# Sorting a graph's edges: by scattered records, and by one-hot products

## The chip, the cores and the metric

One core of a Trainium2 chip. The metric is the device time of one execution in microseconds (us), as the median of several runs. The engines are TensorE (PE in the profile, its weight loads PEld), VectorE (DVE), ScalarE (ACT), GpSimd (POOL) and SyncE (SP, which only issues transfers). SBUF is the memory on the core, DRAM the one outside it.

## The reference, cut to what matters

Four graph layers are applied one after the other to 3125 nodes with 128 features; all four use the same 50,000 edges `src -> dst`, each with a row of `edge_attr_256` and two weights. Segment sums run over `dst` or over `src`, and the second layer needs both directions.

```python
edge_index = jnp.stack([src, dst])
h = jnp.maximum(_layernorm(x, axis=-1), 0.0)
x = x + _L0_gnn_ref(h, edge_index, edge_weight1, ...)   # attention over dst, two layers
h = jnp.maximum(_layernorm(x, axis=-1), 0.0)
x = x + _L1_gnn_ref(h, edge_index, ...)                 # sums over dst and over src
h = jnp.maximum(_layernorm(x, axis=-1), 0.0)
x = x + _L2_gnn_ref(h, edge_attr_256, edge_index, ...)  # softmax over both ends
h = jnp.maximum(_layernorm(x, axis=-1), 0.0)
x = x + _L3_gnn_ref(h, edge_index, edge_weight, ...)    # weighted mean over dst
```

## The kernel before, in words

Nodes lie in NT = 25 tiles of P = 128. Before any layer the kernel brings the edges into an order by target tile ("D") and a second order by source tile ("S"). An order has T = 416 columns of 128 slots (50,000 edges and the padding of each tile). Then it counts how often each pair of nodes is joined. Work is cut into phases, and between two phases all engines meet. The phases up to the first attention pass are:

- `sort_by_target`. The edges are loaded as 128 x 392 keys. DVE marks, for each of the 25 tiles, which edges fall into it (`match`, L310); PE turns the marks into running counts (L359, L360); DVE turns these into slots (a scan, L321, and a predicated copy, L324, for each tile). The slot gives each edge an address in the DRAM array `records`. POOL sends the records there: one indirect transfer for each of the 392 columns (`scatter`, L287), 128 records of 32 bytes at a time. Meanwhile DVE and PE count edges per node (`match_low`, L344, and `count_nodes`, L369). At the end SP reads the records back as `recD`.
- `sort_by_source`. It starts from `recD` and does the same for 416 columns, with a second array of records. 70 of its scatters are issued in the ranking phase; the list `SCATTERED` puts 86 others into the phases that `meanwhile` runs (loading `x`, layer norm `ln0`, the first layer's matmul `gatAl`, and so on). The phase `sortSz` issues the remaining 260 and reads the records back.
- `list_items` (phases `itemsa`, `itemsb`), DVE work with a few matmuls, makes 1024 work items from the S order.
- `count_pairs` (phase `pairs`), 256 groups of four items. For each, DVE makes one-hot matrices (L838), PE multiplies them (L851 to L853), ACT copies the sums out (L865), and the sums are stored to DRAM by SP and POOL (L805). POOL also fetches rows for the first attention pass (`heads`, L164), four gathers for each of 36 groups of columns, which are spread over the 256 groups of items.

What POOL issues goes out in the program's order, so a scatter, a gather and a store wait for each other on its queue.

Of the kernel before, what the change touches and what calls it, by code (L numbers as in the profile page):

```python
# [13 lines left out]
dt = mybir.dt  # L14
F32, I32, BF16 = dt.float32, dt.int32, dt.bfloat16
# [87 lines left out]
def constants(nc, C):  # L103

    with Phase(nc, "cst") as ph:
# [4 lines left out]
        def _(pool):  # L110
# [16 lines left out]
            link(nc.gpsimd.tensor_tensor(C.after16[:], C.ones[:], C.before[:], ALU.subtract))  # L127
# [68 lines left out]
class HeadFetch(AttrFetch):  # L196
# [5 lines left out]
    def index(self, n, t):  # L202
        return self.C.rec["D"][:, t, 0:1].bitcast(I32)
# [9 lines left out]
NI = 1024  # L213
LANES = 4
# [11 lines left out]

class Sorter:

    def __init__(self, nc, ph, brief, C, side, ncol, rec, ntile, count, rec_dram):
        self.nc, self.C, self.ncol = nc, C, ncol  # L230
        self.rec, self.ntile, self.count, self.rec_dram = rec, ntile, count, rec_dram

        self.addr = ph.sb("addr" + side, [P, ncol], I32)
        self.r = ph.sb("r" + side, [P, ncol, RW])

        def sb(name, shape, d=F32):
            return brief.sb(name + side, shape, d)

        self.zero = sb("zero", [P, ncol])
        self.bucketf = sb("bucketf", [P, ncol])  # L240
        self.locf = sb("locf", [P, ncol])
        self.ohb = sb("ohb", [P, NT, ncol], BF16)
        self.low = sb("low", [P, 2, CB, P], BF16)
        self.cum = sb("cum", [P, ncol + 1])
        self.tmp = sb("tmp", [P, ncol])
        self.slot = sb("slot", [P, ncol])
        self.sloti = sb("sloti", [P, ncol], I32)
        self.part = sb("part", [P, ncol], I32)
        self.nta = sb("nta", [P, T])
        self.tot = sb("tot", [P, NT])  # L250
        self.toti = sb("toti", [P, NT], I32)
        self.first = sb("first", [P, NT])
        self.tiles = sb("tiles", [P, NT])
        self.first128 = sb("first128", [P, NT])
        self.p_w = [brief.ps(f"p_w{side}{q}", [P, 512]) for q in range(4)]
        self.p_tot = brief.ps("p_tot" + side, [P, NT])
        self.junk = sb("junk", [P, 2, ncol], BF16)
        self.totalled, self.summed_up = ph.sem("totalled" + side), ph.sem("summed_up" + side)
# [12 lines left out]
    def records_in(self, sp):  # L271
        for u in range(AHEAD):
            sp.wait_ge(self.scattered[u], 16 * sum(c // CB % AHEAD == u for c in range(self.ncol)))
# [2322 lines left out]
```

## Time and profile before

| | us |
|---|---|
| median of 3 runs | 5995.4 (5993.9 to 5996.3) |
| profiled execution | 6003.95 |
| its span, first to last instruction | 6002.4 |
| POOL busy | 3521.1 |
| DVE busy | 3305.0 |
| PE busy | 3288.9 |
| ACT busy | 1043.7 |

Busy time is summed over the span, whose stages have different limits. The first phases, up to the first attention pass, take 1868.8 us of it; what follows is not touched by the change. "Idle before" in a row is how long the engine stood still ahead of its instructions, and the arrow names what ended that.

### The profile page before, as it was taken

To read this page: it belongs to the slowest core of one execution; us is meant where nothing else is said; L and a number is where in the kernel's file an instruction comes from. 1 tells how busy PE (TensorE), PEld (TensorE's weight loads), DVE (VectorE), ACT (ScalarE), POOL (GpSimd) and SP (SyncE) were. 2 spreads that over 40 slices of the span, in tenths; PEclk is the share of its full clock that TensorE was granted. 3 is DMA by queue.
4 is the path that set the end of the run, shared out by engine and by line. 5 is a ranking of instruction groups with operands and counts; after the bars stand their busy time and mean duration, and the time that the engine had idled before them with its cause. 6 is when DMAs were issued, how large, how long until landed. Compare 5 with 4: busy or idle time off the path is not lost. (4 is left out here: it accounts for less than half of the span.)

```text
span 6002.4 us, 79776 instructions
## 1 busy us (share of the span) xinstructions
PE 3288.9 (55%) x20872; PEld 2491.4 (42%) x20873; DVE 3305.0 (55%) x10663; ACT 1043.7 (17%) x3076; POOL 3521.1 (59%) x4441
## 2 busy tenths in 40 slices
PE   2000210004776883466638968968967878853443
PEld 1000010003554762355525645645656777742333
DVE  8000741017556995677767347347367878864444
ACT  0000000003662110111100000000005666620000
POOL 4777277754897874577602723723724767606775
PEclk9999655557996555555558978978989999975555
DMA  7000000003666773444427857848814656612222
GB/s 313 3 3 3 26 17 15 3 14 100 205 209 210 227 215 82 96 101 102 77 47 154 193 105 152 195 103 154 195 51 108 167 152 169 159 28 53 53 53 46
DMA packets 938901, 653.73 MB, mean 109 GB/s; under 512 B 602162, under 2 KB 834236, under 8 KB 934588
## 3 DMA queue, kind: packets, MB, share of 16 engines
q1 hardware_dynamic: 808892, 399.37, 26.4%
q0 software_dynamic: 129664, 250.33, 16.6%
q8 instruction: 147, 2.41, 0.2%
q14 instruction: 198, 1.62, 0.1%
HBM read 440.85 MB, written 208.61 MB: 108 GB/s over the span
## 5 line engine op out<-in xcount | busy, mean ns | idle before, releaser
L287 POOL DMA_INDIRECT recordsS<-sortS_rS,sortS_addrS x416 | 441.5, 1061 | 247.9 <-issue 124.3
L890 POOL DMA_INDIRECT fild_g<-table,fild_ring x416 | 395.4, 950 | 266.3 <-ACT fild_ring L904 139.9
L890 POOL DMA_INDIRECT gatBp_g<-table_head,gatBp_ring x416 | 413.1, 993 | 231.4 <-issue 124.9
L287 POOL DMA_INDIRECT recordsD<-sortD_rD,sortD_addrD x392 | 401.1, 1023 | 183.4 <-issue 119.1
L954 PE MATMUL fild_ps<-fild_g,fild_oh 128*128 128x128 f32 x832 | 213.2, 438 | 352.0 <-DMA fild_g<-table,fild_ring 225.9
L865 ACT CAST pairs_blk<-pairs_p_b 128x512 f16<-128x512 f32 x512 | 286.2, 587 | 644.7 <-PE pairs_p_b L853 564.7
L164 POOL DMA_INDIRECT gcn0e_held_source<-in_edge_attr,recD x180 | 176.4, 980 | 320.1 <-POOLq L86 265.6
L164 POOL DMA_INDIRECT gatAp_held_heads_late<-table_heads,recD x272 | 289.2, 1063 | 96.1 <-issue 82.5
L954 PEld LDWEIGHTS fild_ps<-fild_g,fild_oh 128*128 128x128 f32 x832 | 185.2, 328 | 379.8 <-DVE fild_oh L1005 251.6
L838 DVE TENSOR_TENSOR pairs_oh<-iota,graph_keys 128x1536 bf16<-128x1536 bf16 x256 | 245.2, 959 | 171.0 <-PE pairs_p_b L853 161.7
L851 PE MATMUL pairs_p_b<-pairs_blk,pairs_oh 128*128 128x256 f16 x1024 | 269.0, 290 | 116.7 <-ACT pairs_blk L865 105.2
L164 POOL DMA_INDIRECT gcn1e_held_source<-in_edge_attr,recD x180 | 176.5, 981 | 241.8 <-POOLq L86 187.3
L1017 DVE TENSOR_TENSOR fil_agg<-fil_agg,fild_ps 128x128 f32 x416 | 119.5, 287 | 295.1 <-PE fild_ps L954 249.8
L805 POOL DMA_DIRECT2D pairs<-pairs_blk x384 | 204.9, 542 | 97.2 <-ACT pairs_blk L865 96.2
L446 DVE COPY sortD_loct<-sortD_p_tr 128x128 f32<-128x128 f32 (+1 forms) x4 | 1.1, 280 | 458.2 <-PE sortD_p_tr L460 458.2
L460 PE MATMUL sortD_p_tr<-ident,recD 128*128 128x128 f32 (+1 forms) x4 | 1.1, 432 | 457.2 <-DMA recD<-recordsD 457.2
L852 PE MATMUL pairs_p_b<-pairs_oh 128*128 128x128 bf16 x1024 | 236.5, 231 | 0.0
L853 PE MATMUL pairs_p_b<-pairs_oh 128*128 128x128 bf16 x1024 | 236.4, 231 | 0.0
L1315 POOL COPY attD_hts<-att_ht 128x128 f32 x416 | 104.5, 292 | 221.3 <-POOLq L86 155.7
L954 PE MATMUL gatAp_ps<-gatAp_msg,gatAp_oh 128*128 128x136 f32 x832 | 226.9, 454 | 0.0
L954 PE MATMUL gatBp_ps<-gatBp_msg,gatBp_oh 128*128 128x129 f32 x832 | 217.4, 442 | 0.1
L600 PE MATMUL itemsa_p_tr<-ident,itemsa_loc 128*128 128x128 f32 (+1 forms) x4 | 1.1, 431 | 394.3 <-DVE items_n L583 394.3
(710 smaller groups left out, 10006.8 us busy)
## 6 DMA issues: line engine op xcount, KB each, us to landing
gcnw_strip<-pairs SPq DMA_DIRECT2D x150, 800.0 KB, 6.4
pairs<-sortD_blank SPq DMA_DIRECT2D x27, 1600.0 KB, 38.3
pairs<-pairs_blk SPq DMA_DIRECT2D x640, 64.0 KB
gatAp_g<-head_rows SPq DMA_DIRECT2D x104, 272.0 KB, 2.8
gatAp_rowb<-loc SPq DMA_DIRECT2D x104, 256.0 KB
gatBp_rowb<-loc SPq DMA_DIRECT2D x104, 256.0 KB
attD_g<-attrD SPq DMA_DIRECT2D x104, 256.0 KB, 4.3
attS_g<-attrS SPq DMA_DIRECT2D x104, 256.0 KB, 4.3
```

The source lines that it names most:

```text
L164: pool.indirect_dma_start(self.held[:, slot, q, :], None, self.table, bass.IndirectOffsetOnAxis(ap=self.index(n, n % NG * G + q), axis=0)) ...
L287: pool.indirect_dma_start(self.rec_dram, bass.IndirectOffsetOnAxis(ap=self.addr[:, c:c + 1], axis=0), self.r[:, c, :], None, bounds_check= ...
L805: eng.dma_start(rows, blk[:, g % KB, q, :]).then_inc(stored[q][g % KB], 16)
L838: nc.vector.tensor_tensor(oh[:, g % OH].rearrange("p s q (a b) -> p (s q) a b", b=2), iota, key, ALU.is_equal).then_inc(matched, 1)
L851: nc.tensor.matmul(at, keep, blk[:, (g - 1) % KB, q, :], start=True, stop=False)
L852: nc.tensor.matmul(at[:, 0:P], src, dst, start=False, stop=False)
L853: last = nc.tensor.matmul(at[:, P:2 * P], dst, src, start=False, stop=True)
L865: nc.scalar.copy(blk[:, g % KB, 2 * h:2 * h + 2, :], p_b[g % 2][:, 2 * h:2 * h + 2, :]).then_inc(kept[h], 1)
L890: pool.indirect_dma_start(rows(u, k), None, table, bass.IndirectOffsetOnAxis(ap=ring[:, u, k:k + 1], axis=0)).then_inc(gathered[u], 16)
L954: last = nc.tensor.matmul(at(k), oh[:, k, :], rows[:, k, :], start=True, stop=True)
L1017: nc.vector.tensor_tensor(here, here, ps[u][:, s, 0:W], ALU.add).then_inc(acc_set, 1)
L1315: last = nc.gpsimd.tensor_copy(hts[:, u % 2, k, :], ht[:, bass.ds(nt[k], 1), :].squeeze(1))
```

## The change

Both sorts run in one phase, `sort_edges`, on DVE, PE and ACT, and neither reads records back. Each edge's word is cut into three fields that fit a two-byte number: the other node's number, the lower 12 bits of the edge's number, and a packed third. The edges lie in 396 columns for D and 420 for S, cut into six chunks. For a batch of up to 14 columns (`route`) DVE makes a one-hot matrix of each edge's partition (`ohp`) and of its tile column in the chunk (`ohq`), multiplies `ohp` by two of the fields, and ACT by the third (`weigh_third`, one instruction for each column); PE sums `ohq` x fields over the chunk's columns (`route_pe`, a 128x384 matmul for each column). ACT copies a chunk's sums out, and PE puts the chunk into its place in the order.

Ranking is changed too: the running counts are no longer scanned on DVE. A matmul counts each tile's edges per column, one scan on 96 partitions gives the start of all tiles, a second matmul adds the start to the running count, and a predicated copy takes the slot.

The records in DRAM are still wanted for D alone (`recD` feeds later phases), so POOL still scatters 391 columns. `Sorted.scatter` issues 235 of them in `sort_edges`, 136 in the six phases after it, and the last 20 in `count_pairs`, two for each of its first ten groups; there POOL also reads the records back. The 416 scatters of S are gone.

`x` and the first layer's weights are loaded in `sort_edges`. The counts of edges per node move into `count_pairs`: DVE makes two one-hot matrices for a batch of 14 columns (`match_low`), PE multiplies them, at every fourth group from the eighth on (60 batches). The terms of the edges' weights (`edge_terms`) move there as well, behind group 60. `list_items` also stores the D order's node numbers.

```diff
-        return self.C.rec["D"][:, t, 0:1].bitcast(I32)
+        return self.C.head_index[:, t:t + 1]
...
+CH = {"D": 66, "S": 70}
+CHUNKS = 6
+NCOL = {side: CH[side] * CHUNKS for side in "DS"}
+NMAX = max(NCOL.values())
+EDGE_COLUMNS = EC + 1
...
+def batches(side):
+    return [(c, min(CB, (c // CH[side] + 1) * CH[side] - c), c // CH[side])
+            for chunk in range(CHUNKS) for c in range(chunk * CH[side], (chunk + 1) * CH[side], CB)]
...
+    def match_buckets(self):
+        W, n = self.W, self.n
+        for b in range(NT):
+            self.nc.vector.tensor_scalar(W.ohb[:, b, 0:n], W.bucket[:, 0:n], float(b), None,
+                                         ALU.is_equal).then_inc(self.oh_made, 1)
...
+        for b in range(NT):
+            dve.wait_ge(self.ranked, b + 1)
+            nc.vector.copy_predicated(W.v[:, 0:n], W.ohb[:, b, 0:n].bitcast(dt.uint16),
+                                      W.p_w[b % 4][:, 0:n]).then_inc(self.taken, 1)
+            dve.wait_ge(self.taken, b + 1)
...
+    def route(self, V, dve):
+        nc, C, W = self.nc, self.C, self.W
+        for i, (c0, k, chunk) in enumerate(self.batches):
+            if i >= 2:
+                dve.wait_ge(self.moved, i - 1)
+            iota = C.iota16[:].rearrange("p (a b) -> p a b", b=2).unsqueeze(1).to_broadcast([P, k, HALF, 2])
+            def halves(v):
+                return v.rearrange("p k (a b) -> p k a b", b=2)
+            def spread(v):
+                return v[:, c0:c0 + k, :].unsqueeze(2).to_broadcast([P, k, HALF, 2])
+            ohp, ohq = W.ohp[:, i % 2, 0:k, :], W.ohq[:, i % 2, 0:k, :]
+            nc.vector.tensor_tensor(halves(ohp), iota, spread(W.partk[:]), ALU.is_equal).then_inc(self.ohp_made, 1)
+            nc.vector.tensor_tensor(halves(ohq), iota, spread(W.qk[:]), ALU.is_equal).then_inc(self.ohq_made, 1)
+            dve.wait_ge(self.ohp_made, i + 1)
+            for f in range(2):
+                nc.vector.tensor_tensor(halves(W.prod[:, i % 2, 0:k, f, :]), halves(ohp), spread(W.xk[:, f]),
+                                        ALU.mult).then_inc(self.weighed, 1)
+            if i == 0:
+                self.tables(V, dve)
+        dve.wait_ge(self.placed, CHUNKS)
...
+            act.wait_ge(self.ohp_made, i + 1)
+            for j in range(k):
+                last = nc.scalar.activation(W.prod[:, i % 2, j, 2, :], W.ohp[:, i % 2, j, :], ACT.Copy,
+                                            scale=W.x3[:, c0 + j:c0 + j + 1])
+            last.then_inc(self.third, 1)
...
+        for b in range(NT):
+            nc.tensor.matmul(W.p_w[b % 4][:, 0:n], W.sel[0:Q3, b, :], W.base[0:Q3, 0:n], start=False,
+                             stop=True).then_inc(self.ranked, 1)
+            if b + 4 < NT:
+                pe.wait_ge(self.taken, b + 1)
+                nc.tensor.matmul(W.p_w[b % 4][:, 0:n], C.before16[:], W.ohb[:, b + 4, 0:n], start=True, stop=False)
...
+        for i, (c0, k, chunk) in enumerate(self.batches):
+            pe.wait_ge(self.ohq_made, i + 1)
+            pe.wait_ge(self.weighed, 2 * i + 2)
...
+            for j in range(k):
+                last = nc.tensor.matmul(W.p_w[chunk % 2][:, 0:FIELDS * P], W.ohq[:, i % 2, j, :],
+                                        W.prod[:, i % 2, j].rearrange("p f m -> p (f m)"),
+                                        start=(c0 + j == chunk * self.ch), stop=(c0 + j == (chunk + 1) * self.ch - 1))
+            last.then_inc(self.moved, 1)
...
+    def scatter(self, pool, count):
...
+        columns = range(self.done, min(self.done + count, EDGE_COLUMNS))
...
+    def records_in(self, pool):
+        for u in range(AHEAD):
+            pool.wait_ge(self.scattered[u], 16 * sum(c // CB % AHEAD == u for c in range(EDGE_COLUMNS)))
+        pool.dma_start(self.C.rec["D"][:].rearrange("p t w -> p (t w)"),
+                       self.records.rearrange("(p t) w -> p (t w)", p=P)).then_inc(self.rec_loaded, 16)
...
+            G.scatter(pool, SCATTERED["sort"])
...
+        @block.scalar
+        def _(act):
+            D.weigh_third(act)
+            S.weigh_third(act)
...
+            pe.wait_ge(consts, 1)
+            D.rank_pe(pe)
+            D.route_pe(pe)
+            S.rank_pe(pe)
+            S.route_pe(pe)
...
+            D.match_buckets()
...
+            D.rank(V, dve)
+            D.keys(V)
...
+            v.tensor_copy(G.addr[:], W.f[0][:, 0:m]).then_inc(G.addr_ready, 1)
+            D.route(V, dve)
...
+            V.link(v.tensor_copy(C.head_index[:], f[0][:, t]))
...
+            V.ts(G.loc["D"][:], f[1][:, t], -1.0, ALU.add)
...
+            S.match_buckets()
...
+            S.rank(V, dve)
+            S.keys(V)
+            S.route(V, dve)
...
+            V.link(v.tensor_copy(C.index["S"], f[0][:, t]))
...
-SCATTERED = (("ranks", 70), ("in", 12), ("norm", 14), ("a", 8), ("linear", 30), ("b", 8), ("save", 14))
...
+SCATTERED = {"sort": 235, "norm": 15, "linear": 28, "b": 11, "save": 6, "itemsa": 14, "itemsb": 62}
...
+        counts = [(s, t, min(CB, T - t)) for s in range(2) for t in range(0, T, CB)]
+        COUNT_FROM, COUNT_EVERY, TERMS_AT = 8, 4, 60
...
             def fetch(g):
+                if G.done < EDGE_COLUMNS:
+                    G.scatter(pool, 2)
+                    if G.done == EDGE_COLUMNS:
+                        G.records_in(pool)
...
+            def match_low(n):
+                side, t, k = counts[n]
+                if n >= 2:
+                    dve.wait_ge(counted, n - 1)
+                for out, width, key in ((low, P, lock), (bucket, BW, bucketk)):
+                    last = nc.vector.tensor_tensor(
+                        out[:, n % 2, 0:k, :].rearrange("p k (a b) -> p k a b", b=2),
+                        C.iota16[:, 0:width].rearrange("p (a b) -> p a b", b=2).unsqueeze(1).to_broadcast([P, k, width // 2, 2]),
+                        key[side][:, t:t + k, :].unsqueeze(2).to_broadcast([P, k, width // 2, 2]), ALU.is_equal)
+                    last.then_inc(low_ready, 1)
...
+                if counts_at(g) is not None:
+                    match_low(counts_at(g))
+                if g == TERMS_AT:
+                    dve.wait_ge(G.rec_loaded, 16)
+                    edge_terms(V, C, R, G.loc["D"][:], 8)
+            dve.wait_ge(counted, len(counts))
+            for k, side in enumerate("DS"):
+                V.link(nc.vector.tensor_copy(C.cnt[side][:], p_cnt[k][:]))
 
         @block.tensor
         def _(pe):
@@ -853,6 +1112,14 @@
                     last = nc.tensor.matmul(at[:, P:2 * P], dst, src, start=False, stop=True)
...
+                    side, t, k = counts[n]
+                    pe.wait_ge(low_ready, 2 * n + 2)
+                    for j in range(k):
+                        last = nc.tensor.matmul(p_cnt[side][:], low[:, n % 2, j, :], bucket[:, n % 2, j, 0:NT],
+                                                start=(t + j == 0), stop=(t + j == T - 1))
+                    last.then_inc(counted, 1)
 
...
-            R = GatRows(top, 8, g("Wskip1"), h)
-            def meanwhile(scatter):
-                load_nodes(nc, a, x, scatter("in"))
+            C.pairs_cleared = top.sem("pairs_cleared")
...
+                C.tile_iota = graph.sb("tile_iota", [P, T])
+                G = Sorted(nc, graph, C, records)
+                flat = [v[:].rearrange("p a b -> p (a b)") for v in (h, R.stp, R.tab, R.skip)]
...
-                          8, h, t136, scatter)
-            build_graph(nc, C, a, records, meanwhile)
+                gat_start(nc, C, "gatA", R, g("Wskip1"), 8, h, t136, scatter)
+                keys = graph.sb("keys", [P, NG_ITEMS, 3, LANES, 2], BF16)
+                places = graph.sb("places", [1, NI], I32)
+                list_items(nc, C, G, keys, places)
+                count_pairs(nc, C, a, G, R, keys, places)
```

## Rows read from the trace of the kernel before

**Rows 1.** The page's busy time of the engines, share of the span, instructions.

```profile
PE 3288.9 (55%) x20872; PEld 2491.4 (42%) x20873; DVE 3305.0 (55%) x10663; ACT 1043.7 (17%) x3076; POOL 3521.1 (59%) x4441
```

**Rows 2.** Busy by phase: PE, PEld, DVE, ACT, POOL, granted clock, DMA share, GB/s.

```profile
0.00:86.80 86.80, 20.48 (x52) 4.39 (x53) 68.31 (x111) 14.19 (x51) 10.49 (x21) 1.00 0.83 346
86.80:607.00 520.20, 23.03 (x392) 19.06 (x392) 69.48 (x53) 0.00 (x0) 401.12 (x392) 1.00 0.11 36
607.00:706.00 99.00, 22.59 (x56) 5.01 (x56) 72.05 (x122) 13.41 (x50) 0.03 (x1) 0.71 0.10 38
706.00:816.30 110.30, 23.86 (x416) 19.70 (x416) 73.00 (x55) 0.00 (x0) 89.17 (x70) 0.50 0.03 3
816.30:1297.60 481.30, 23.25 (x75) 18.19 (x75) 53.35 (x42) 4.97 (x7) 352.38 (x346) 0.52 0.06 11
...
1419.80:1868.80 449.00, 307.48 (x3072) 234.68 (x3072) 245.55 (x257) 286.20 (x512) 382.16 (x564) 0.91 0.64 196
```

**Rows 3.** Timelines of DVE, ACT, PE: start, us, engine, line, operands, count.

```profile
1420.23 4.36 DVE L838 TENSOR_TENSOR pairs_oh<-iota,graph_keys 128x1536 bf16<-128x1536 bf16 x5
...
4602.73 1.28 ACT L1441 ACTIVATE attD_e<-attD_low,attD_nmn 128x128 f32<-128x128 f32 x4 [0.96 <-DVE attD_df L1402]
4603.92 0.19 ACT L1443 ACTIVATE attD_f<-attD_df 128x4 f32<-128x4 f32 x1
...
3309.74 20.48 PE L2067 MATMUL gcn0e_ps<-gcnw_tterms,gcnw_strip 128*128 128x384 bf16 x125
...
641.69 0.55 PE L359 MATMUL sortSr_p_wS<-sortSr_ohbS,before 128*128 128x416 bf16 x1
642.03 0.55 PE L360 MATMUL sortSr_p_wS<-sortSr_ohbS,after 128*128 128x415 bf16 x1
```

**Rows 4.** DVE by line, first sort: count, busy us, mean ns, idle before.

```profile
L344 DVE TENSOR_TENSOR sortD_lowD<-iota_row,sortD_locfD 128x1792 bf16<-128x1792 f32 x28 | 54.3, 2025 | 0.0
L321 DVE TENSOR_TENSOR_SCAN sortD_cumD<-sortD_p_wD,sortD_first128D,sortD_zeroD 128x392 f32<-128x392 f32 x25 | 25.8, 1033 | 0.9
L324 DVE COPY_PREDICATED sortD_slotD<-sortD_ohbD,sortD_cumD 128x392 f32<-128x392 uint16 x25 | 15.0, 598 | 0.9
```

**Rows 5.** POOL's scatters by line: 960 to 1297, 705 to 722, 722 to 781.

```profile
L287 POOL DMA_INDIRECT recordsS<-sortS_rS,sortS_addrS x262 | 254.6, 972 | 82.2 <-issue 79.5 <-PEq L86 2.7
...
L287 POOL DMA_INDIRECT recordsS<-sortS_rS,sortS_addrS x12 | 13.0, 1086 | 102.4 <-DVE sortS_addrS L333 99.0 <-issue 3.4
...
L287 POOL DMA_INDIRECT recordsS<-sortS_rS,sortS_addrS x32 | 51.0, 1593 | 9.8 <-issue 9.8
```

**Rows 6.** Timelines of DVE and POOL in the layer norm, DVE at 705.

```profile
847.20 3.49 DVE L1669 TENSOR_TENSOR ln_tmp<-h_now 128x3200 f32<-128x3200 f32 x1
...
848.31 3.22 POOL L287 DMA_INDIRECT recordsS<-sortS_rS,sortS_addrS  x1 [0.31 <-issue]
...
705.15 16.46 DVE L1678 SCALAR_TENSOR_TENSOR sortSr_ntaS<-graph_tile_iota,sortSr_firstS,sortSr_ntaS 128x416 f32<-128x416 f32 x24
```

**Rows 7.** Hand-overs: timelines of DVE and SP, and transfer issues.

```profile
839.93 3.49 DVE L1696 TENSOR_REDUCE ln_stat<-x_now 128x25 f32<-128x3200 f32 x1 [17.39 <-PEq L86]
884.14 0.49 DVE L1568 COPY gatAl_xs<-h_now 128x640 f32<-128x640 f32 x1 [0.51 <-PEq L86]
...
867.35 0.36 SPq L1784 DMA_DIRECT2D gatA_w<-in_L_gnn_W  x1
...
943.98 0.39 SPq L1743 DMA_DIRECT2D table_heads<-gatA_tab  x1
...
table_head<-gatB_tab SPq DMA_DIRECT2D x1, 1612.5 KB, 11.9
...
1304.93 0.53 DVE L570 COPY indexS<-graph_recS 128x416 int32<-128x416 int32 x1 [363.14 <-PEq L86]
```

**Rows 8.** POOL by line in the pair counting, 1424 to 1856.

```profile
L805 POOL DMA_DIRECT2D pairs<-pairs_blk x384 | 204.9, 542 | 97.2 <-ACT pairs_blk L865 96.2 <-issue 0.8
L164 POOL DMA_INDIRECT pairs_held_heads<-table_heads,recD x144 | 156.7, 1088 | 43.8 <-issue 23.1 <-ACT pairs_blk L865 20.7
```

## What I expected before the change was run

> **What bounds the kernel now.** I read the page first, then the busy time by phase, then timelines where an engine waits. On the page no engine is above 59% of the span [rows 1], which says little: it is an average over stages with different limits. The phases show more. From 86.8 to 607 POOL issues 392 scatters, while DVE and PE are busy for 69 and 23 us of 520; from 706 to 1297.6 it issues the 416 of the second sort, and again the others mostly stand still [rows 2]. A scatter left alone costs (254.6 + 79.5)/262 = 1.275 us of POOL's queue, of which 0.97 is busy and 0.30 issue [rows 5]. So 808 scatters fill the first 1298 us but for the rankings ahead of them (86.8 and 99.0 us, [rows 2]), in which POOL has nothing to send. The pair counting is bound by POOL as well: 382.2 us busy [rows 2], 23.1 of issue and 20.7 of waits at the gathers make 426 of the 432 us from its first store to its last [rows 8].
>
> **The frame of the sum.** All that the change touches ends at 1868.8 [rows 2]; what follows keeps its time. I rebuild that part and compare the two. The profiled execution took 6003.95, 8.5 more than the median of the runs, so what is saved in the trace is taken off 5995.4.
>
> **Ranking D.** The first scatter went at 86.8. For each tile DVE now spends one predicated copy (0.60) where it spent a scan and a copy (1.03 + 0.60, [rows 4]): with 0.1 for the hand-shake 25 x 0.7 = 17.5 in place of 25 x 1.7 = 42.5. Loads start some 4 us earlier, as DVE no longer clears the records in front of them. Added are two turns to PE and back, arithmetic on 96 partitions, the keys and the third field, an estimate of 9 (some 20 operations at 0.3 to 0.6). The addresses are ready at about 67 (bounds 62, nothing added, and 87, nothing won).
>
> **The products.** The trace has no such loop, but each engine has a near row. A DVE product over 14 columns has 1792 two-byte elements; five of 1536 ran in 4.36 [rows 3], so one takes 1.02 and the four of a batch 4.1. ACT does 14 scalings of 128 columns; four with a per-partition operand took 1.19 from the first to the next instruction [rows 3], so 0.297 each and 4.16 a batch. PE does 14 matmuls of 384 columns; 125 took 20.48 [rows 3] at 2.4 GHz, so 0.164 each and 2.3 a batch. At the lower level, where 416 columns took 0.34 [rows 3], it is 4.4. PE waits for ACT's field, and DVE's batch after next waits for PE, so two batches last at least 1.02 + 4.16 + 2.3 = 7.5, or 9.6 at the low clock. DVE and ACT, which are level, therefore set 4.2 a batch, or PE 4.8. D has 396/14 = 28.3 full batches and S 30: 119 and 126, plus 8 each for tables, filling and draining. Bounds: 4.1 a batch, and four times the 2.03 that 1792 elements took with a four-byte input [rows 4], 8.1. I take 4.2, because every operand here has two bytes, as in the faster row.
>
> **Between the products.** Ranking S took 99.0 [rows 2]. Without the scans it is 74. Without the hand-over, the clearing of two record arrays and the address arithmetic, and with the unpacking of three fields, I take 57 (45 to 74). With 5 for unpacking behind S, DVE, PE and ACT are done at 67 + 127 + 57 + 134 + 5 = 390.
>
> **POOL in the background.** Its cover is not free. In the layer norm a scatter started at 848.31, inside a DVE operation with two SBUF inputs, and ended at 851.53, 0.84 after that operation [rows 6]. At 705 DVE ran 24 such operations in 16.46, one each 0.686, and a scatter took 1.086 + 0.28 = 1.37, just two of them [rows 5, 6]. Under matches of 2.03 [rows 4] it took 1.59 + 0.31, about one of them [rows 5]. So a scatter waits for the end of the operation that runs, and the next one asks 0.84 + 0.30 = 1.14 later. The four products have two SBUF inputs each and last 1.02, less than that: one scatter for two products, 2.04. The 261 us of products let out 128, the 57 between some 40 at 1.4. At 390 POOL has sent 168 of its 235, and 67 x 1.275 = 86 follow with nobody beside them: the phase ends at 476. If it were not held, 67 + 235 x 1.275 = 367 would lie under the 390.
>
> The Trainium skill (SBUF — State Buffer, section Who interferes with whom) says that a Vector instruction with two SBUF inputs and a GpSimd instruction that reads SBUF exclude each other, the later one blocking until the first is done; the page's summary advises against hiding a GpSimd-issued DMA under Vector work. The trace agrees with the block, but not with a full stop: one scatter got out at the end of an operation in each of these rows. Taken as a full stop, it is the third rival below.
>
> **From there to the pairs.** The phase that loaded `x` goes; from the layer norm's start to the table's store it was 839.9 to 944.0 = 104. The weights' phase in it, 867.4 to 884.1, is gone (17), and four more scatters in places where POOL ends last add 5: 92. Storing the table and meeting 17 (such a table landed after 11.9) [rows 7]. `list_items` took 1304.9 to 1419.8 = 115 [rows 2, 7]; 4 more for eight more copies and for POOL's 76 scatters there, which alone take 97. With 5 to enter, 233: the pairs start at 709 instead of 1419.8.
>
> **Pair counting.** POOL bounds it, so its 20 scatters cost their 25.5, and the read-back, which waits for the last of them to land, some 3. The stores of a lane and a half of four queue behind these, and ACT waits for the stores. DVE gets 60 batches of about 1.4 (1.02 and a fifth of that, and start-up); with four groups of 0.96 that is 5.2 of the 6.5 us that four groups now take (432/256 each). PE gets 14 narrow matmuls, under 1 us, at every fourth group, where it is now busy for 307 of 449 us [rows 2]. Neither becomes the bound. `edge_terms` holds DVE for 8 us once; ACT may be eight groups ahead of the stores, so POOL has work (8 if not). The gathers are held a little more, 144 x 0.04 = 6. Together 449 + 34 = 483 (475 to 510).
>
> **Costed at nothing.** The loads of `x` and the weights go ahead of the 27 clearing stores on SP's queue; they are wanted at 480, the stores at 709, and ranking and products cover both; uncovered, the loads cost the 24 us that their phase took (816 to 840). The match for the node counts (54 us a sort, [rows 4]) stood under POOL's scatters, so taking it away from there saves nothing by itself.
>
> **Sum.** 476 + 233 + 483 = 1192 instead of 1868.8: 677 less, 5318, which I round to 5320.
>
> **Rivals.** (1) POOL isn't held, since it gets in at the short gaps of each batch: the phase ends at 390, 86 earlier, 5234. For it: a scatter needs only an operation's end. Against: at 0.686 it paid for each second one. (2) The products are slower: at 8.1 a batch they take 58.3 x 3.9 = 227 more, the phase ends at 617 (one scatter for each product keeps POOL in step), 141 later: 5459. It decides from 4.2 + 86/58.3 = 5.7 a batch. For it: operands of two formats, and three engines nearly level, so that each wait adds. Against: the fast row has the same pattern of access. (3) POOL is stopped outright in the products, so that the scatter isn't in the background at all: 40 sent at 390, 195 x 1.275 = 249 behind, 639: 5481. Against it: rows 5. (4) The other side, slower than before: ACT's scaling column by column. To lose all 677 a batch would have to last 5.7 + 677/58.3 = 17.3, 1.2 us for each scaling instead of 0.297.
>
> **Chances.** The forecast, 5280 to 5390: 0.50; (1): 0.21; (2), between 5390 and 5470: 0.17; (3): 0.06; other costs above that: 0.05; (4) or no change: 0.01. From 5225 to 5450 lie the forecast, most of (1) and most of (2), 0.83. The low bounds of all terms together with (1) give 5210, the high ones lie over 5480; I cut at both ends. A difference under 0.2%, 12 us, can hardly be told from none. Faster 0.98, same 0.01, slower 0.01.
>
> **What would show it.** The first scatter near 67; scatters of about 2.0 under the products and 1.275 behind them; DVE's last product near 385, and POOL last in the phase, near 476; the first match of the pairs near 709; the pair counting some 34 longer, with POOL still full. The prediction is wrong if a batch lasts over 5.7, or if scatters keep to 1.3 under the products.

## The result, and the profile after

The changed kernel takes 5326.7 us (median of 4 runs, 5320.4 to 5341.7) against 5994.65 for the kernel before beside it: a ratio of 0.889, 95% interval 0.8871 to 0.8909. The profiled execution took 5326.5, its span is 5324.8, so 677.6 of the span of before are gone. The forecast was 5320.

The page's busy time, to be read against [rows 1]:

```profile
PE 3449.7 (65%) x21828; PEld 2578.7 (48%) x21829; DVE 3451.3 (65%) x10986; ACT 1261.2 (24%) x3804; POOL 3205.4 (60%) x4033
```

POOL is busy for 316 us less, every other engine for more. The stages, as busy time by stretch (PE, PEld, DVE, ACT, POOL, then PE's granted clock, DMA share, GB/s):

```profile
0.00:88.05 88.05, 29.69 (x92) 11.06 (x93) 57.62 (x138) 1.28 (x1) 20.52 (x29) 0.70 0.87 348
88.05:226.70 138.65, 88.16 (x414) 43.51 (x414) 118.37 (x130) 119.61 (x402) 114.74 (x76) 0.85 0.34 134
226.70:300.85 74.15, 32.06 (x92) 11.63 (x92) 48.34 (x121) 0.00 (x0) 57.09 (x57) 0.56 0.03 4
300.85:435.20 134.35, 80.10 (x438) 41.57 (x438) 125.87 (x129) 125.31 (x426) 113.63 (x69) 0.95 0.02 3
435.20:487.00 51.80, 0.00 (x1) 0.00 (x0) 6.29 (x13) 0.00 (x0) 35.46 (x36) 0.52 0.03 3
487.00:710.20 223.20, 47.26 (x157) 29.38 (x157) 131.01 (x171) 4.97 (x7) 161.22 (x140) 0.58 0.06 12
710.20:1191.20 481.00, 331.25 (x3904) 266.69 (x3904) 322.54 (x386) 284.43 (x512) 418.09 (x585) 0.86 0.65 187
```

These are: ranking D, products D with their hand-over, unpacking and ranking S, products S, POOL alone, the phases up to the pairs, the pair counting. They answer to [rows 2]: 808 scatters, with the two rankings ahead of them, had filled most of 1298 us there; here DVE and ACT are busy for over 85% of both product stretches (118.4 and 119.6 of 138.7) while POOL works beside them. Behind them POOL still has 40 us to itself.

DVE in ranking D, from the timeline (start, us, engine, line, operands, and what ended the idle time):

```profile
44.04 0.59 DVE L368 COPY_PREDICATED h_now<-sort_ohb,sort_p_w 128x396 f32<-128x396 uint16 x1
45.63 0.60 DVE L368 COPY_PREDICATED h_now<-sort_ohb,sort_p_w 128x396 f32<-128x396 uint16 x1 [1.00 <-PE sort_p_w L461]
77.63 2.48 DVE L368 COPY_PREDICATED h_now<-sort_ohb,sort_p_w 128x396 f32<-128x396 uint16 x4 [1.00 <-PE sort_p_w L461]
```

The copy of 0.60 comes every 1.60, with 1.00 of waiting for PE. I had put 0.7. DVE and POOL in the first product loop:

```profile
191.71 1.70 POOL L524 DMA_INDIRECT records<-graph_r,graph_addr  x1 [0.31 <-issue]
192.48 1.09 DVE L412 TENSOR_TENSOR sort_ohp<-iota,sort_partk 128x1792 f16<-128x1792 bf16 x1
193.48 1.09 DVE L413 TENSOR_TENSOR sort_ohq<-iota,sort_qk 128x1792 f16<-128x1792 bf16 x1
193.72 1.70 POOL L524 DMA_INDIRECT records<-graph_r,graph_addr  x1 [0.30 <-issue]
194.49 2.09 DVE L416 TENSOR_TENSOR sort_prod<-sort_ohp,sort_xk 128x1792 f16<-128x1792 f16 x2
195.72 1.70 POOL L524 DMA_INDIRECT records<-graph_r,graph_addr  x1 [0.31 <-issue]
```

Products follow each other every 1.00, four of them 4.01 a batch. A scatter that starts at 191.71 ends at 193.41, which is 0.84 after the product that ended at 192.57; the next one starts 0.31 later, misses the product boundary at 193.48 and gets out at the one after it. One scatter per two products is what [rows 6] had suggested. Counted in the timeline over the whole second loop, 51 of 63 steps from scatter to scatter are 2.0 to 2.2. Behind the loops, from 442 to 482, POOL is free (by line: count, busy us, mean ns, idle before):

```profile
L524 POOL DMA_INDIRECT records<-graph_r,graph_addr x31 | 30.1, 972 | 9.4 <-issue 9.4
```

That is 0.97 busy and 0.30 issue, as in [rows 5]. The last scatter of the phase ends at 481.3, and the layer norm begins (timeline of DVE and POOL):

```profile
487.13 3.49 DVE L1963 TENSOR_REDUCE ln_stat<-x_now 128x25 f32<-128x3200 f32 x1 [45.19 <-PEq L86]
487.81 0.97 POOL L524 DMA_INDIRECT records<-graph_r,graph_addr  x1 [6.49 <-PEq L86]
489.09 0.97 POOL L524 DMA_INDIRECT records<-graph_r,graph_addr  x1 [0.30 <-issue]
```

This reduction has one input in SBUF, and scatters pass under it in 0.97. The pair counting starts at 710.5 (DVE's first match), and POOL's work in it, to be read against [rows 8], is:

```profile
L1031 POOL DMA_DIRECT2D pairs<-pairs_blk x384 | 205.6, 545 | 10.7 <-ACT pairs_blk L1132 10.3
L163 POOL DMA_INDIRECT pairs_held_heads<-table_heads,gatA_head_index x144 | 168.0, 1167 | 43.8 <-issue 27.7 <-ACT pairs_blk L1132 16.1
L524 POOL DMA_INDIRECT records<-graph_r,graph_addr x20 | 23.4, 1169 | 6.1 <-issue 4.3 <-ACT pairs_blk L1132 1.8
L531 POOL DMA_DIRECT2D recD<-records x1 | 0.6, 584 | 1.7 <-DMA records<-graph_r,graph_addr 1.7
```

POOL is busy for 418.1 of 481.0 there and issues or waits briefly in the rest, so it is full. The next phase begins at 1198.9 (SP's first transfer issue), where it began at 1868.8 before: 669.9 of the 677.6 lie in the part that I rebuilt, and the untouched rest was 7.7 shorter in this execution (4125.9 instead of 4133.6).

### The profile page after: what moved, and what is told of

It reads as the page before. It is cut to its first block and busy times, and to the rows that moved or that the text cites. A ratio compares the mean times of both kernels' runs of the same rounds, so it can differ in the third digit from the quotient of the medians.

```text
span 5324.8 us, 81866 instructions
## 1 busy us (share of the span) xinstructions
PE 3449.7 (65%) x21828; PEld 2578.7 (48%) x21829; DVE 3451.3 (65%) x10986; ACT 1261.2 (24%) x3804; POOL 3205.4 (60%) x4033
## 5 line engine op out<-in xcount | busy, mean ns | idle before, releaser
L524 POOL DMA_INDIRECT records<-graph_r,graph_addr x391 | 501.9, 1284 | 193.4 <-issue 174.2
L163 POOL DMA_INDIRECT gatAp_held_heads_late<-table_heads,gatA_head_index x272 | 290.7, 1069 | 96.6 <-issue 82.2
L438 ACT ACTIVATE sort_prod<-sort_ohp,h_now 128x128 f16<-128x128 f16 x816 | 241.3, 390 | 178.9 <-DVE sort_ohp L412 178.9
L2361 ACT ACTIVATE gcnw_hd<-gcnw_hd 128x128 f32<-128x128 f32 x75 | 23.2, 309 | 1033.7 <-DVE gcnw_hd L2405 1033.7
L1111 PE MATMUL pairs_p_b<-pairs_oh 128*128 128x128 bf16 x1024 | 242.3, 237 | 0.0
L1112 PE MATMUL pairs_p_b<-pairs_oh 128*128 128x128 bf16 x1024 | 242.1, 236 | 0.0
L491 PE MATMUL sort_p_w<-sort_prod,sort_ohq 128*128 128x384 f16 x816 | 161.1, 355 | 113.8 <-ACT sort_prod L438 113.8
L2353 PE MATMUL gcn2e_ps<-gcnw_tterms,gcnw_strip 128*128 128x384 bf16 x1250 | 204.8, 328 | 0.0
```

The costliest lines, as they stand in the source:

```text
L163: pool.indirect_dma_start(self.held[:, slot, q, :], None, self.table, bass.IndirectOffsetOnAxis(ap=self.index(n, n % NG * G + q), axis=0)) ...
L438: last = nc.scalar.activation(W.prod[:, i % 2, j, 2, :], W.ohp[:, i % 2, j, :], ACT.Copy, scale=W.x3[:, c0 + j:c0 + j + 1])
L524: self.nc.gpsimd.indirect_dma_start(self.records, bass.IndirectOffsetOnAxis(ap=self.addr[:, c:c + 1], axis=0), self.r[:, c, :], None, boun ...
L1111: nc.tensor.matmul(at[:, 0:P], src, dst, start=False, stop=False)
L1112: last = nc.tensor.matmul(at[:, P:2 * P], dst, src, start=False, stop=True)
L2353: last = nc.tensor.matmul(ps[i % GROUPS][:, h, 0:3 * F], held(i)[:, j, :], terms(j, h), start=(j == 0), stop=(j == NT - 1))
```

## The experiments

All runs in one table; times within the profiled execution. Not all ran on one chip, so totals are compared as ratios to the kernel before on the same chip; 0.001 is 6 us.

| run | ratio to before, 95% interval | first scatter | last scatter of the sorting phase | first match of the pairs |
|---|---|---|---|---|
| the changed kernel | 0.8890 (0.8871 to 0.8909) | 89.1 | 481.3 | 710.5 |
| e5_unchanged | 0.8891 (0.8876 to 0.8906) | 89.1 | 479.7 | 709.5 |
| e1_rank_order | 0.8854 (0.8840 to 0.8869) | 72.4 | 464.1 | 694.8 |
| e2_ten_columns | 0.8817 (0.8802 to 0.8832) | 89.1 | 440.4 | 670.2 |
| e3_seventeen_columns | 0.8872 (0.8855 to 0.8889) | 89.0 | 482.2 | 711.8 |
| e4_twentythree_columns | 0.8850 (0.8835 to 0.8865) | 89.1 | 457.6 | 687.1 |
| e6_no_counts | 0.8860 (0.8844 to 0.8875) | 89.1 | 475.9 | 705.1 |
| e7_scatters_moved | 0.8892 (0.8877 to 0.8906) | 89.1 | 443.4 | 670.4 |
| e8_order_and_ten | 0.8792 (0.8777 to 0.8807) | 72.3 | 428.1 | 658.7 |
| e9_order_and_mixed | 0.8811 (0.8796 to 0.8826) | 72.5 | 409.8 | 664.3 |
| e10_split_matches | 0.8817 (0.8802 to 0.8831) | 72.3 | 424.1 | 655.9 |
| e11_pool_last | 0.9296 (0.9278 to 0.9315) | 430.2 | 730.7 | 959.1 |
| e12_tables_later | 0.8794 (0.8779 to 0.8808) | 72.3 | 423.2 | 652.6 |

The theory: POOL's queue sets the end of the sorting phase and of the pair counting. It starts when the addresses are ready, needs 1.275 for each scatter, and is held by DVE's products. The rivals: DVE's chain sets the end; or POOL is slowed in proportion to DVE's busy share.

### e1: PE's order in the ranking

```diff
-            if b + 4 < NT:
-                pe.wait_ge(self.taken, b + 1)
-                nc.tensor.matmul(W.p_w[b % 4][:, 0:n], C.before16[:], W.ohb[:, b + 4, 0:n], start=True, stop=False)
+            if b and b + 3 < NT:
+                pe.wait_ge(self.taken, b)
+                nc.tensor.matmul(W.p_w[(b + 3) % 4][:, 0:n], C.before16[:], W.ohb[:, b + 3, 0:n], start=True, stop=False)
```

> Theory (POOL's queue sets the end of the sorting phase, and the ranking is late because PE waits for a tile's copy before it sends the next tile's matmul): with the next tile's matmul put ahead of that wait, the copies come every 0.68 us instead of 1.60, the addresses are ready at 68 instead of 88, the last scatter of the phase ends at about 462 instead of 481; of the second ranking's equal gain nothing shows, since POOL ends last. Total 5307. Rival (the chain of DVE sets the end of the phase): both rankings count, 5287. Rival (the matmuls themselves take 1.60 a tile at the low clock): no change, 5327.

The copies, from DVE's timeline:

```profile
45.51 1.25 DVE L368 COPY_PREDICATED h_now<-sort_ohb,sort_p_w 128x396 f32<-128x396 uint16 x2 [0.38 <-PE sort_p_w L461]
47.11 1.25 DVE L368 COPY_PREDICATED h_now<-sort_ohb,sort_p_w 128x396 f32<-128x396 uint16 x2 [0.35 <-PE sort_p_w L461]
```

Two copies per 1.60, 0.80 a tile (expected 0.68). The first scatter goes 16.7 earlier and the last one 17.2 earlier (464.1 against 481.3, or 479.7 in e5), although S's ranking, shorter by the same amount, lets DVE finish its last product at 391.2 instead of 429.9. So POOL's queue sets the end, not DVE's chain. From its first to its last scatter POOL takes 391.7 (464.1 - 72.4), as long as before (481.3 - 89.1 = 392.2). The ratio is 0.0037 lower, 22 us, with an uncertainty of some 12.

### e2, e3, e4: the width of a batch

```diff
-    return [(c, min(CB, (c // CH[side] + 1) * CH[side] - c), c // CH[side])
-            for chunk in range(CHUNKS) for c in range(chunk * CH[side], (chunk + 1) * CH[side], CB)]
+    widths = {"D": (11,) * 6, "S": (10,) * 7}[side]      # e2
+    widths = {"D": (17, 17, 16, 16), "S": (18, 18, 17, 17)}[side]      # e3
+    widths = {"D": (22, 22, 22), "S": (24, 23, 23)}[side]      # e4
+    return [(chunk * CH[side] + sum(widths[:i]), w, chunk) for chunk in range(CHUNKS) for i, w in enumerate(widths)]
```

Of the three lines one stands in each kernel. In e3 and e4 the one-hot matrices lie in the space of `ohb` and of `recD`, which are idle then, and DVE waits for `pad_stored` once ahead of D's products; the first scatter goes at the same time.

> Batches of 11 columns (D) and 10 (S), so that a DVE product lasts 0.80 and 0.74 instead of 1.00. Theory (a scatter gets out only at the end of a DVE operation, and asks again 1.14 later): each second operation lets one out, one per 1.60 and 1.47 instead of 2.00; some 180 leave under the products instead of 145, POOL's last scatter of the phase ends at 435 to 447, about level with DVE. Total 5285 to 5295. Rival (POOL is slowed in proportion to DVE's busy share): scatters stay near 1.9, DVE pays some 5 for 72 more instructions, total 5327 to 5332.

> Batches of 16 to 18 columns; a DVE product lasts 1.14 to 1.27. Theory, first form (the next scatter asks 1.14 after an operation's end and needs nothing ahead of the next end): one scatter for each operation, about 1.28, POOL's last scatter at 442 or before, total 5288. Theory, second form (a free scatter takes 0.97, a held one ends 0.84 after the operation, so it must have begun 0.13 ahead of the end): the next end is missed, one scatter for two operations, 2.3 to 2.5, some 118 under the products instead of 145, last scatter near 515, total 5360. Rival (slowed by DVE's busy share): 1.9 as before, 5327.

> Batches of 22 (D) and 23 or 24 (S) columns; a DVE product lasts 1.54 and 1.64. Theory, in both forms: one scatter for each operation, 1.54 to 1.64 instead of 2.00; some 171 under the products instead of 145, last scatter of the phase near 450, total 5294. Rival (slowed by DVE's busy share): 1.9, 5327. Rival (a longer operation holds POOL longer): 3.1 to 3.3 a scatter, 88 under the products, total near 5395.

Steps from scatter to scatter, counted in the timelines over the whole loops: e2 mostly 1.5 in S (67 of 83) and 1.6 in D (57 of 73), e4 mostly 1.5 to 1.7 (59 of 77 in S, 60 of 73 in D), and e3 both 2.3 to 2.5 and 1.3. Under the products 158 scatters left in e2, 141 in e3 and 152 in e4, against 133 in e5. In e2 one scatter leaves per two operations of 0.74 (DVE and POOL in S's products):

```profile
310.08 0.82 DVE L413 TENSOR_TENSOR sort_ohq<-iota,sort_qk 128x1280 f16<-128x1280 bf16 x1
310.58 1.16 POOL L524 DMA_INDIRECT records<-graph_r,graph_addr  x1 [0.30 <-issue]
310.82 1.55 DVE L416 TENSOR_TENSOR sort_prod<-sort_ohp,sort_xk 128x1280 f16<-128x1280 f16 x2
312.05 1.17 POOL L524 DMA_INDIRECT records<-graph_r,graph_addr  x1 [0.30 <-issue]
```

The two kinds of e3 stand side by side (17 columns, 2176 elements, then 18 columns, 2304):

```profile
363.55 1.28 DVE L413 TENSOR_TENSOR recD<-iota,sort_qk 128x2176 f16<-128x2176 bf16 x1
364.75 2.49 DVE L416 TENSOR_TENSOR sort_prod<-sort_ohb,sort_xk 128x2176 f16<-128x2176 f16 x2
364.79 2.10 POOL L524 DMA_INDIRECT records<-graph_r,graph_addr  x1 [0.30 <-issue]
367.16 1.35 DVE L412 TENSOR_TENSOR sort_ohb<-iota,sort_partk 128x2304 f16<-128x2304 bf16 x1
367.19 2.17 POOL L524 DMA_INDIRECT records<-graph_r,graph_addr  x1 [0.30 <-issue]
368.43 1.35 DVE L413 TENSOR_TENSOR recD<-iota,sort_qk 128x2304 f16<-128x2304 bf16 x1
369.66 0.97 POOL L524 DMA_INDIRECT records<-graph_r,graph_addr  x1 [0.30 <-issue]
369.69 2.63 DVE L416 TENSOR_TENSOR sort_prod<-sort_ohb,sort_xk 128x2304 f16<-128x2304 f16 x2
370.94 0.97 POOL L524 DMA_INDIRECT records<-graph_r,graph_addr  x1 [0.30 <-issue]
372.22 0.97 POOL L524 DMA_INDIRECT records<-graph_r,graph_addr  x1 [0.30 <-issue]
```

Under products of 1.20 a scatter is held over two; products of 1.27 it follows step by step at 1.275, as if they weren't there. So the second form of the theory holds in kind: a scatter must have begun some time ahead of an operation's end to get out at it. How long is less than the 0.13 that I had worked out from 0.97 - 0.84. The scatter at 364.79 began 0.05 ahead of the end of the operation at 363.55 and missed it; the one at 370.94 began 0.11 ahead of an end and got out. Over all runs with scatters under products, 1447 began inside a product that had another right behind it. All 56 that began less than 0.06 ahead of its end missed it; of the other 1391 all but 26 got out at it, the 26 being the 19 long holds (see e12) and seven that ended some 1.04 behind it. The next scatter asks 0.84 + 0.30 = 1.14 after an end, so my estimate is that operations about 1.20 apart just miss; 1.27, the next length that was run, doesn't. The time doesn't go with DVE's busy share: e2 has the highest of the four (0.979 and 0.982 of its product loops, against 0.913 and 0.975 in e5) and lets out the most. That e3 as a whole came out level (711.8 instead of 709.5 to 710.5) and not at 5360 is because I counted its 18-column batches among those that miss. By the ratios e2 is 44 us below the unchanged kernel (expected 32 to 42) and e4 25 (expected 33), each with an uncertainty of some 12.

### e6 and e7: the pair counting

e6 leaves out `match_low` and its matmuls; e7 changes `SCATTERED["sort"]` from 235 to 205.

> The changed kernel again, so that the next three stand beside it on one chip. The first match of the pair counting near 710, the ratio to the kernel before 0.889.

> Leaves out the node counts in the pair counting (116 products of DVE and 832 narrow matmuls; a constant stands for the counts). Theory (POOL's queue bounds the pair counting, the counts lie beside it): the phase stays within 6 us of the changed kernel's 481. Rival (DVE or PE has become the bound there): DVE's 83 us or PE's 31 come off in part, 20 us or more.

> 30 of the 235 scatters leave the sorting phase for the pair counting (two for each of its first 25 groups instead of 10). Theory (POOL's queue bounds both): the sorting phase ends some 38 earlier, just behind DVE (its layer norm starts near 449 instead of 487), the pair counting takes some 38 more, the total stays within 8. Rival (the pair counting has room on POOL, which the scatters fill): up to 38 faster. Rival (a scatter there also delays the stores on which ACT waits): slower by 10 or more.

POOL's gathers by line, e5 and then e6:

```profile
L163 POOL DMA_INDIRECT pairs_held_heads<-table_heads,gatA_head_index x144 | 167.2, 1161 | 43.8 <-issue 28.6 <-ACT pairs_blk L1132 15.2
```

```profile
L163 POOL DMA_INDIRECT pairs_held_heads<-table_heads,gatA_head_index x144 | 153.4, 1065 | 43.8 <-ACT pairs_blk L1121 23.2 <-issue 20.7
```

From the first match to the next phase's first gather e5 takes 488.1 and e6 473.3, 14.8 less; the gathers' busy time alone falls by 13.8. The ten kernels with the same pair counting (all but e6, e7 and e10) take 484.2 to 495.0 for it, so e6 lies clear of them. So the node counts are not free, as I had it, and not because DVE or PE became the bound: the products that DVE does besides (322.5 us busy against 254.3) hold the gathers. My expectation (6 at most) and its rival (20 or more) both missed the size. The medians differ by 21, but some 4 of that lies ahead of the pair counting, where nothing was edited. In e7 the layer norm starts at 446.8 instead of 485.5 and the pair counting takes 530.6, 42.5 more; the medians are 5332.45 and 5333.13. POOL's queue is full in both places, and a scatter costs 1.42 in the pair counting, where DVE holds it, and 1.275 behind the products.

### e8 and e9: both gains, and widths chosen for POOL

> The matmul order of e1 and the batches of e2 together. Theory: the two gains are of different terms of POOL's queue (when it starts, and how long it is held), so they add up: the pair counting starts at about 710 - 16 - 40 = 654, less up to 6, since the second ranking is shorter and DVE is done at 397; total some 56 below the changed kernel, 5271 where that has 5327. Rival (DVE's chain now sets the end): 397 + 6 + 224 = 627, 83 below.

> The matmul order of e1, and batch widths chosen by when a scatter can get out: 18, 18, 10, 10, 10 columns for D (a product lasts 1.27 or 0.74, so one scatter per 1.28 or 1.48) and 20, 20, 20, 10 for S (1.41 or 0.74: one per 1.41 or 1.48). Theory: against e8 some 20 more scatters leave under the products, POOL's last one of the phase ends near 405 instead of 428, total 20 to 25 below e8 (5251 where e8 has 5276). Rival (uneven batches leave gaps between DVE, ACT and PE): the products last 10 or more longer and DVE sets the end, 5260 to 5275. Rival (at 18 columns the next end is missed, 2.5 a scatter): above e8, 5285.

e8 takes 5276.25 where e5, on the same chip, takes 5333.13: 56.9 less, about the sum of the two (22 and 44 by the ratios). With e12 (a ratio of 0.8794 against 0.8792) it is the fastest kernel here. In e9 the scatters did as expected (94 under the products of D, one per 1.43; the last at 409.8, expected 405), but the layer norm starts at 439.9, for the products of S last 158 instead of 130. Busy time by stretch of S's products in e9, and a wait in them:

```profile
267.20:425.60 158.40, 97.48 (x409) 48.38 (x410) 123.09 (x105) 124.20 (x420) 113.96 (x95) 0.74 0.02 3
```

```profile
321.10 1.49 DVE L412 TENSOR_TENSOR sort_ohb<-iota,sort_partk 128x2560 f16<-128x2560 bf16 x1 [5.14 <-PE sort_p_w L491]
```

PE's granted clock there is 0.74, where it is 0.94 in e8, DVE and ACT wait some 5 us in four of the six chunks, and DVE's chain, not POOL, sets the end. Whether the uneven batches or the lower clock that comes with them make most of it, these runs don't tell; e3 and e4, wide but nearly even, have some of both (clock 0.77 and 0.81, products of S 144.5 and 135.2). That is the first rival, and the total, 5286, is above even its 5260 to 5275. The third rival's 5285 fits the total, but scatters didn't miss at 18 columns. Against e8 the ratio is 0.0019 higher, 11 us, which the noise doesn't tell from none: the gain didn't come, and a loss isn't shown.

### e10: shorter matches in the pair counting

```diff
-                nc.vector.tensor_tensor(oh[:, g % OH]..., iota, key, ALU.is_equal).then_inc(matched, 1)
+                for s in range(3):
+                    nc.vector.tensor_tensor(oh[:, g % OH, s]..., iota, key, ALU.is_equal).then_inc(matched, 1)
...
-                pe.wait_ge(matched, g + 1)
+                pe.wait_ge(matched, 3 * g + 3)
```

The wide match of the node counts is cut in two in the same way (not shown).

> e8, and in the pair counting each match of DVE is cut into three (512 elements, an estimate of 0.35 each instead of 0.957 for all) and the wide match of the node counts into two. Theory (a gather or scatter of POOL is held to the end of the DVE operation that runs): the gathers' mean falls from 1.16 to about 1.02 and the scatters' from 1.16 to 1.05, 164 of them save some 21, the pair counting lasts 467 instead of 488 from its first match to the next phase's first gather; total 5255 where e8 has 5276. Rival (the gathers are slow for another reason, such as the DMA queue): their mean stays, no change. Rival (DVE, with some 35 us more of instructions, becomes the bound): slower than e8.

It failed: the pair counting takes 494.5 instead of e8's 488.5, within the 484.2 to 495.0 of the uncut matches, so there is no gain, and a loss isn't shown there (the ratio is 0.0025 higher than e8's, 15 us with an uncertainty of 12). In the profiled execution two single waits ate the gain. The first, in the timeline:

```profile
663.72 3.77 DVE L1089 TENSOR_TENSOR pairs_oh<-iota,graph_keys 128x512 bf16<-128x512 bf16 x11
665.10 11.96 POOL L524 DMA_INDIRECT records<-graph_r,graph_addr  x1 [0.30 <-issue]
```

A scatter was held for 11.96 while DVE ran short matches without a stop, and a gather for 12.07 at 802.65. Both ended when DVE next stopped, some 30 operations later. Without these and one of 3.21 the gathers' mean is 1.05 ((164.5 - 12.07 - 3.21)/142; expected 1.02) and the scatters' 1.05, as expected. An operation's end is thus an opening most of the time, but not always. DVE's 35 us of additional work (357.5 busy against 322.6) didn't become the bound: POOL's busy time rose by 5.9 and the stage by 6.0.

### e11: POOL behind the sorts

```diff
+            pool.wait_ge(S.placed, CHUNKS)
             G.scatter(pool, SCATTERED["sort"])
```

> The changed kernel, with one wait more: POOL issues its 235 scatters only when DVE, PE and ACT are done with both sorts. Theory (DVE isn't slowed by the scatters beside it): the products keep their pace (D 130 to 135, S 129), DVE is done at 435 to 442, then 235 x 1.275 = 300 follow, the pair counting starts at 965 instead of 710, total 5582. Rival (each held scatter costs DVE too): the products are 10 us or more shorter without them, total 5570 or less.

DVE's products with no scatter beside them take 131.2 and 128.7; with them, in the five kernels with these batches (the changed one, e1, e5, e6 and e7), 128.0 to 134.6 and 129.0 to 131.1. A cost of the held scatters to DVE doesn't show. The total is 5578 (two runs), 0.0405 or 243 above the changed kernel by the ratios: that is what sending the scatters in the background is worth. It is less than the 300 of 235 x 1.275, because in the changed kernel, too, POOL's last scatter comes 51 behind the end of the products (481.3 against 429.9).

### e12: the long hold

`route` calls `tables` behind batch 4 instead of batch 0.

> e8 with the tables of the products (nine short DVE operations) behind the fifth batch instead of the first. In every run so far one scatter near the start of each product loop was held for 8 operations in a row (6 to 13 us), while later ones get out at the first operation's end. Theory (it comes where DVE may run ahead of PE for two batches without a stop): the long hold stays at the start, in batches 0 to 2, for at least 8 operations (6 us or more), and nothing long comes near the fifth batch; total 5270 to 5282, as e8. Rival (the operations of the tables bring it about): the start shows holds of one operation only, and the long hold comes behind the fifth batch, some 15 us later; total as e8.

```profile
278.12 0.82 DVE L412 TENSOR_TENSOR sort_ohp<-iota,sort_partk 128x1280 f16<-128x1280 bf16 x1
```

```profile
278.65 6.27 POOL L524 DMA_INDIRECT records<-graph_r,graph_addr  x1 [0.30 <-issue]
```

At the start no scatter is held for long, and in S the long hold (6.27) comes with the first product behind the tables. That speaks for the rival, though the tables end 0.5 before the hold begins, so what they leave behind is open. In D there is no long hold, but that says little: I had overlooked that e2, e6, e9 and e10 have none in D either, with the tables at the start, and e10's sorting phase is that of e8, which has one. In all, 19 of 24 product loops have one, S always. Each of the 19 began 0.53 to 0.55 us into the first product behind the tables; the scatter that got away in D of e2, e6, e9 and e10 began at the same place, the one in e12 at 0.88. So the tables fix the place, and what decides there isn't shown. The total is e8's.

## Why the prediction came out right, step by step

| step | predicted | measured |
|---|---|---|
| addresses ready, products D start | 67 | 88 |
| products D | 127 | 134.6 (129.7 in e5) |
| between the products | 57 | 78.2 |
| products S | 134 | 129.0 |
| DVE done with both sorts | 390 | 442 |
| POOL's last scatter of the phase | 476 | 481.3 |
| from there to the first match | 233 | 229 |
| pair counting, to the next phase | 483 | 488.7 |
| end of the rebuilt part | 1192 | 1198.9 |

**Ranking was mis-sized, twice.** "0.1 for the hand-shake" was the step that failed: 25 copies took 36 us, not 17.5. PE runs its instructions in order: it waits for a tile's copy before it sends the matmul that refills that buffer, and the next tile's last matmul stands behind that one. So two matmuls and a copy follow each other, 1.60. I had read the four buffers of PSUM as if they let PE run ahead. e1 shows it: the same work in another order takes 0.80 a tile. This made the addresses 21 late, and the part between the products as well.

**Why that cost so little.** Late addresses delay POOL one for one (e1: 16.7 and 17.2). The longer ranking of S costs POOL nothing, since scatters pass it nearly unheld (59 in 78 us, 1.33 each); e1, with both rankings some 17 shorter, gained 17 and not 34. POOL's own account: 481.3 - 89.1 = 392 = 235 x 1.275 (300) + 93 of holds; I had 409 - 300 = 109 of holds. Of the 16 less, some 8 come from the products, where one left per 1.94 and not 2.04 (136 in 263.6), with the products 1.00 apart and openings where DVE waited for PE; 3 from between the products; and 5 from the unpacking behind S, during which my sum let POOL send nothing. So 22 late and 16 less held: 5 off. DVE's end, which I had 52 too early, isn't on the path as long as POOL ends behind it.

**The products** kept the pace that I took: 4.01 a batch, with ACT at 4.1 (70 scalings in 20.55, 0.294 each). Rivals (2) and (4) needed 5.7 and 17.3. **POOL under the products** was held as forecast, so rival (1), the unheld one, fell. Rival (3), the full stop, fell as well: POOL sent 136 scatters under products. Here the Trainium skill's rule (SBUF — State Buffer, section Who interferes with whom) and the runs agree on the block; e2 to e4 add what decides its cost, the step between operation ends, and the advice of that page's summary against such cover, taken as a ban, would have cost the 243 us of e11. The same section of the Trainium skill also says that an operation with at most one SBUF input doesn't contend outside the two-port modes; the trace agrees for the reduction at 487.13, under which scatters keep 0.97. Not every operation with one input lets them pass, though: the `tensor_scalar` at 230.24 (L693, 416 elements in 0.38) held one from 230.31 to 231.47, 0.84 behind its end; whether it ran in such a mode the trace doesn't show.

**Pair counting.** POOL was the bound, as said (e7). I had 34 more and measured 39.7: the 20 scatters and the read-back came to 31.8 (29.5 + 2.3) for 28.5, and the gathers were held by 11.3 more (168.0 - 156.7) for 6. That the node counts hold the gathers is shown by e6.

**Two slips in the working, on which nothing hangs.** Four groups of the pair counting took 4 x 432/256 = 6.75 us, not 6.5. And the row from which I took PE's pace "at the lower level" (416 columns in 0.34) stands in a stretch with a granted clock of 1.00 (641 to 643), so it doesn't show that level.

**What is partly luck.** That 16 us less of holds nearly made up for 22 us of late addresses is luck, as the two have nothing to do with each other. The rebuilt part ended 7 later than forecast and the rest of this execution was 7.7 shorter, so 677 forecast and 677.6 measured agree better than their parts do. Three steps were some 20 or more off, and the total wasn't, since POOL's queue took up only the first of these errors, and most of that was made up.

## What to carry to other kernels

When an engine's DMA issue hides under another engine's operations, cost it by when it can get out: here at the end of an operation, and the length of the operations, not their sum, decided (products of 1.00 let out a scatter per 2.00, of 1.20 one per 2.4, of 0.74 or 1.54 one per 1.5 to 1.6, of 1.27 one per 1.275, as if alone). PE, which waited on its consumer ahead of its next independent instruction, lost the use of its four buffers (1.60 a tile; 0.80 in the other order); look at the program's order before you cost a hand-shake. And find the queue that ends last: of 52 us of error in DVE's chain only the 22 ahead of the first scatter counted, and in e1 the 17 us by which S's ranking got shorter won nothing.

## What the runs showed of the hardware that I had not expected

- A scatter takes 0.97 free; held, it ends 0.84 behind an operation's end. One that starts less than 0.06 ahead of an end waits for the next (56 of 56): 2.4 a scatter under products of 1.20, 1.275 under 1.27.
- In 19 of 24 product loops one scatter was held for 8 operations in a row, 8.4 us in the changed kernel, 12.7 in e4 and 6.3 in e8, until DVE stopped for PE; e10 has two of 12 us in the pair counting. Nearly all others got out at the first end that they could. Each began 0.53 to 0.55 us into the first product behind the tables, and e12 moved it with them in S; what it is stays open. The first one, from the timelines of POOL and DVE in the changed kernel:

```profile
95.43 1.08 DVE L412 TENSOR_TENSOR sort_ohp<-iota,sort_partk 128x1792 f16<-128x1792 bf16 x1
95.98 8.40 POOL L524 DMA_INDIRECT records<-graph_r,graph_addr  x1 [0.30 <-issue]
...
105.57 1.09 DVE L412 TENSOR_TENSOR sort_ohp<-iota,sort_partk 128x1792 f16<-128x1792 bf16 x1 [2.04 <-PE sort_p_w L491]
```

- Holding shows in one direction only: DVE's products take no longer with scatters beside them (131.2 and 128.7 us without, 128.0 to 134.6 and 129.0 to 131.1 with them).
